# First-layer projection of a two-layer graph network: one 32-bit product, or three products of 16-bit halves

## The diff under test

The projection becomes three 16-bit products (high by high, high by low, low by high) per 128 columns of input. ScalarE normalizes each row twice, once to 16 bits and once to 32; GpSimd subtracts the one from the other; one DMA per tile, issued on ScalarE's queue, turns both halves, six tiles ahead of the product. TensorE's turns and VectorE's copy of them are gone. The weights are scaled by their largest magnitude and split once, by a sequence over VectorE, TensorE and ScalarE ahead of the first product; the copy of the result scales back. The split of the second layer's weights stays in the same stage, its subtractions set between GpSimd's row subtractions. ScalarE's loop is unrolled.

```diff
...
+ROWS = 8
...
+        NORMED = 6
...
-                sp.dma_start(w_dram[m, :, :], wsplit[:, m, :, :].rearrange("p s n -> p (s n)")).then_inc(w_out, 16)
+                sp.dma_start(w_dram[m, :, :], wsplit[m].rearrange("p s n -> p (s n)")).then_inc(w_out, 16)
...
-            pool.wait_ge(w_abs, 4)
-            nc.gpsimd.partition_all_reduce(wmax_all, wmax, P, RMAX).then_inc(w_max, 1)
-            for m in range(4):
-                pool.wait_ge(w_hi, m + 1)
-                nc.gpsimd.tensor_tensor(wsplit[:, m, 1, :], wf[:, m, :], wsplit[:, m, 0, :], ALU.subtract).then_inc(w_lo, 1)
+            pool.sem_inc(a_h_lo, 2)
+            for t in range(NT):
+                pool.wait_ge(a_h, 2 * t + 2)
+                nc.gpsimd.tensor_tensor(halves_a[:, t % ROWS, 1, :], ha[t % 2], halves_a[:, t % ROWS, 0, :], ALU.subtract).then_inc(a_h_lo, 1)
+                if t == TB * (AHEAD + 2) + NORMED - 1:
+                    pool.wait_ge(w_abs, 4)
+                    nc.gpsimd.partition_all_reduce(wmax_all, wmax, P, RMAX).then_inc(w_max, 1)
+                m = (t - TB * (AHEAD + 2) - NORMED - 1) // 2
+                if t > TB * (AHEAD + 2) + NORMED and t % 2 and m < 4:
+                    pool.wait_ge(w_hi, m + 1)
+                    nc.gpsimd.tensor_tensor(wsplit[m][:, 1, :], wf[:, m, :], wsplit[m][:, 0, :], ALU.subtract).then_inc(w_lo, 1)
...
-            def norm_a(g, j):
-                t = g * TB + j
-                if j == 0:
-                    act.wait_ge(nmr_done, g + 1)
-                act.wait_ge(a_tr, t + 1)
-                nc.scalar.activation(ha[:, j, :], nodes[:, bass.ds(t, 1), :].rearrange("p o d -> p (o d)"), ACT.Relu,
-                                     bias=nmr[:, bass.ds(t, 1)], scale=rstd[:, bass.ds(t, 1)]).then_inc(a_h, 1)
...
-            def block_a(g, more_stats, more, weights=(), at=None):
-                if more_stats:
+            def norm_a(t):
+                if t % TB == 0:
+                    act.wait_ge(nmr_done, t // TB + 1)
+                if t >= ROWS:
+                    act.wait_ge(row_in[(t - ROWS) % NORMED], 16 * ((t - ROWS) // NORMED + 1))
+                nc.scalar.activation(halves_a[:, t % ROWS, 0, :], nodes[:, t, :], ACT.Relu,
+                                     bias=nmr[:, t:t + 1], scale=rstd[:, t:t + 1]).then_inc(a_h, 1)
+                act.wait_ge(a_h_lo, t + 1)
+                nc.scalar.activation(ha[t % 2], nodes[:, t, :], ACT.Relu,
+                                     bias=nmr[:, t:t + 1], scale=rstd[:, t:t + 1]).then_inc(a_h, 1)
...
+            def turn_row(t):
...
+                act.wait_ge(a_h_lo, 2 + t + 1)
+                if t >= ROWS:
+                    act.wait_ge(a_mm, 2 + t - ROWS + 1)
+                nc.scalar.dma_start(hta[:, t % ROWS, :, :, :].rearrange("p s c n -> p (s c) n"),
+                                    halves_a[:, t % ROWS, :, :].rearrange("p s n -> p (s n)"), transpose=True).then_inc(row_in[t % NORMED], 16)
...
+            def split_w0():
+                act.wait_ge(w0_seq, 6)
+                for c in range(FC):
+                    nc.scalar.activation(w0_sb[:, c, :], w0_sb[:, c, :], ACT.Copy, scale=w0_scale).then_inc(w0_hi, 1)
+                for c in range(FC):
+                    act.wait_ge(w0_hi, c + 1)
+                    nc.scalar.copy(w0_split[:, 0, c, :], w0_sb[:, c, :]).then_inc(w0_hi, 1)
...
+            def block_a(g, weights=()):
+                if g + AHEAD < NB:
...
-                    if more:
-                        norm_a(g + 1, j)
+                    if t + NORMED < NT:
+                        norm_a(t + NORMED)
+                    if t + NORMED - 1 < NT:
+                        turn_row(t + NORMED - 1)
...
-                            nc.scalar.copy(wsplit[:, m, 0, :], wf[:, m, :]).then_inc(w_hi, 1)
+                            if m:
+                                act.wait_ge(w_lo, m)
+                            nc.scalar.copy(wsplit[m][:, 0, :], wf[:, m, :]).then_inc(w_hi, 1)
...
-                    settled(act)
-                    nc.scalar.copy(nodes[:, bass.ds(t, 1), :].rearrange("p o d -> p (o d)"), bank[2 + j % 2]).then_inc(a_mx, 1)
-                    if (at, j) in TURN_AT:
-                        turn(*TURN_AT[at, j])
+                    nc.scalar.activation(nodes[:, t, :], bank[2 + j % 2], ACT.Copy, scale=w0_over).then_inc(a_mx, 1)
+                    if (g, j) in TURN_AT:
+                        turn(*TURN_AT[g, j])
...
-            for g in range(AHEAD):
-                std_a(g)
-                if g == 0:
-                    for j in range(TB):
-                        norm_a(0, j)
-            with act.Fori(0, AHEAD + 2) as g:
-                block_a(g, True, True)
-            block_a(AHEAD + 2, True, True, (0, 1), AHEAD + 2)
-            block_a(AHEAD + 3, True, True, (2, 3), AHEAD + 3)
-            block_a(NB - 2, False, True, (), NB - 2)
...
-            block_a(NB - 1, False, False, (), NB - 1)
+            std_a(0)
+            for t in range(TB):
+                norm_a(t)
+                if t:
+                    turn_row(t - 1)
+            turn_row(TB - 1)
+            split_w0()
+            std_a(1)
+            for t in range(TB, NORMED):
+                norm_a(t)
+                if t > TB:
+                    turn_row(t - 1)
+            for g in range(NB):
+                block_a(g, {AHEAD + 2: (0, 1), AHEAD + 3: (2, 3)}.get(g, ()))
...
-            dve.sem_inc(a_ht, 2)
...
-            def copy_ha(t, j):
-                dve.wait_ge(a_tr, TB + t + 1)
-                dve.wait_ge(a_mm, t + 1)
-                nc.vector.tensor_copy(hta[:, j % 2, :, :], bank[j % 2].rearrange("p (c n) -> p c n", c=FC)).then_inc(a_ht, 1)
+            def factor_w0():
...
+                dve.wait_ge(w0_in, 16 * FC)
+                nc.vector.tensor_reduce(w0_max, w0_sb.rearrange("p (k c) n -> p k (c n)", k=2), AX.X, ALU.max,
+                                        apply_absolute_value=True).then_inc(w0_seq, 1)
+                dve.wait_ge(w0_sent, 1)
+                nc.vector.tensor_reduce(nm2_max, bank[7][0:2, 0:P], AX.X, ALU.max).then_inc(w0_seq, 1)
+                dve.wait_ge(consts_ready, CONSTS)
+                dve.wait_ge(w0_seq, 2)
+                nc.vector.tensor_scalar(nm2_two, identf[0:2, 0:2], nm2_max, None, ALU.mult).then_inc(w0_seq, 1)
+                dve.wait_ge(w0_sent, 2)
+                nc.vector.tensor_reduce(w0_top, bank[7][:, P:P + 2], AX.X, ALU.max).then_inc(w0_seq, 1)
+                dve.wait_ge(w0_seq, 4)
+                nc.vector.tensor_scalar(w0_over, w0_top, 1e-12, 1.0 / W_TOP, ALU.max, ALU.mult).then_inc(w0_seq, 1)
+                dve.wait_ge(w0_seq, 5)
+                nc.vector.reciprocal(w0_scale, w0_over).then_inc(w0_seq, 1)
...
+            def low_w0():
+                for c in range(FC):
+                    dve.wait_ge(w0_hi, FC + c + 1)
+                    nc.vector.tensor_tensor(w0_split[:, 1, c, :], w0_sb[:, c, :], w0_split[:, 0, c, :], ALU.subtract).then_inc(w0_lo, 1)
...
-                    if more or j < 2:
-                        copy_ha(t + 2, j)
...
-                    copy_ha(0, 0)
-                    copy_ha(1, 1)
+                    factor_w0()
+                    low_w0()
...
-            pe.sem_inc(a_tr, TB)
...
-            def transpose_a(t, j):
-                pe.wait_ge(a_h, t + 1)
-                pe.wait_ge(a_ht, t + 1)
-                for c in range(FC):
-                    last = nc.tensor.transpose(bank[j % 2][:, c * P:(c + 1) * P], ha[:, j % TB, c * P:(c + 1) * P], identf[:, :])
-                last.then_inc(a_tr, 1)
...
-            def block_a(g, more):
...
-                for j in range(TB):
-                    t = g * TB + j
-                    if more or j < 2:
-                        transpose_a(t + 2, j + 2)
-                    pe.wait_ge(a_ht, 2 + t + 1)
-                    pe.wait_ge(a_mx, t + 1)
-                    for c in range(FC):
-                        last = nc.tensor.matmul(bank[2 + j % 2], hta[:, j % 2, c, :], w0_sb[:, c, :], start=c == 0, stop=c == FC - 1)
-                    last.then_inc(a_mm, 1)
...
-            transpose_a(0, 0)
-            transpose_a(1, 1)
-            pe.wait_ge(w0_in, 16 * FC)
-            with pe.Fori(0, NB - 1) as g:
-                block_a(g, True)
...
-            block_a(NB - 1, False)
+            pe.wait_ge(w0_seq, 1)
+            nc.tensor.transpose(bank[7][0:2, 0:P], w0_max, identf[:, :]).then_inc(w0_sent, 1)
+            pe.wait_ge(w0_seq, 3)
+            nc.tensor.matmul(bank[7][:, P:P + 2], onesf[0:2, :], nm2_two, start=True, stop=True).then_inc(w0_sent, 1)
...
+            for t in range(NT):
+                pe.wait_ge(row_in[t % NORMED], 16 * (t // NORMED + 1))
+                pe.wait_ge(a_mx, t + 1)
+                for n, (hs, ws, c) in enumerate(PRODUCTS):
+                    if t == 0:
+                        pe.wait_ge(w0_lo, c + 1)
```

(19 more changed lines are left out.)

## What the kernel has to compute

```python
h = jnp.maximum(_layernorm(x, axis=-1), 0.0)
# layer 0
mx = jnp.einsum('nf,hfd->hnd', h, W)                  # the projection
t_j = jnp.einsum('hnd,hd->hn', mx, a_dst)
s_i = jnp.einsum('hnd,hd->hn', mx, a_origin)
logits = s_i[:, :, None] + t_j[:, None, :]
attn = jax.nn.softmax(jnp.where(adj[None] > 0, logits, neg_inf), axis=-1)
x = x + transpose(jnp.einsum('hij,hjd->hid', attn, mx))
# layer 1: the same norm, then keys, queries, values, masked softmax attention,
# the output product, and the residual
```

## Baseline

| what | read from the profile |
| --- | --- |
| TensorE, VectorE, ScalarE, GpSimd busy over the span | 98%, 69%, 61%, 63% |
| TensorE busy from 50 to 200 us | 42.52, 36.99 and 36.39 us of 50 each |
| VectorE busy in the same three stretches | 43.39, 45.27 and 45.94 us of 50 each |
| ScalarE busy in the same three stretches | 18.81, 20.34 and 16.34 us of 50 each |
| granted TensorE clock in them, and from 250 us | 0.93, 0.90, 0.86; 1.00 |
| DMA share from 20 to 50, 50 to 100, 100 to 150 us | 1.09, 0.04, 0.49 |
| two 16-bit 128x512 products with their 24-column one in the chain (L1219) | 0.44 us |
| GpSimd subtraction 128x512, 32 to 16 bits, in the second layer (L533) | 1155 ns |
| issue of one DMA turn on ScalarE's queue (L616), least, median, most | 1247, 1277, 6146 ns |
| from that issue to landing, least, median, most | 3.1, 5.3, 17.7 us |

### Its profile

How to read it: one execution, slowest core, us unless ns; L and a number is a source line. 1 busy time by engine, 2 the same in 40 slices (tenths; PEclk the granted TensorE clock), 3 DMA queues, 4 the chain that set the end, 5 groups by cost and what they waited for, 6 DMA issues and landing times.

```text
span 2853.2 us, 43023 instructions
## 1 busy us (share of the span) xinstructions
PE 2787.8 (98%) x16567; PEld 1015.2 (36%) x16583; DVE 1955.0 (69%) x2232; ACT 1745.3 (61%) x1711; POOL 1785.8 (63%) x828
## 2 busy tenths in 40 slices
PE   8789999999999999999999999999999999999999
PEld 4334444444444233333333333333333333333333
DVE  7897565542333677777867767777777776787776
ACT  2430000013332888778878878887887887888786
POOL 0200000003332799888979979988897997898797
PEclk9899999999999999999999999999999999999999
DMA  7339998763222000100100010010010001001000
GB/s 224 101 76 294 236 289 257 254 192 89 63 66 77 35 5 20 41 12 8 42 26 5 30 41 5 20 35 19 8 42 26 5 27 45 5 12 38 27 1 23
DMA packets 189837, 201.07 MB, mean 70 GB/s; under 512 B 124496, under 2 KB 140880, under 8 KB 188624
## 3 DMA queue, kind: packets, MB, share of 16 engines
q1 hardware_dynamic: 122064, 181.70, 19.6%
q10 hardware_dynamic: 67584, 16.79, 4.9%
HBM read 127.14 MB, written 46.14 MB: 61 GB/s over the span
## 4 chain that ended last, share of the span: by engine, by line
PE 69%; POOL 17%; DVE 6%; issue 4%; ACT 2%; DMA 1%; SPq 0%; DVEq 0%; POOLq 0%; ACTq 0%
PE bank L1380 20%; POOL work L564 17%; PE score L1344 16%; PE score L1219 15%; PE score L1311 6%; PE score L1358 4%; PE score L1297 3%; PE score L1364 3%; DVE work L1125 2%; ACT score L750 1%; PE bank L1389 1%; PE score L1203 1%; DVE nodes L927 1%; DVE wide L931 1%; DVE wide L813 1%
## 5 line engine op out<-in xcount | busy, mean ns | idle before, releaser
L564 POOL TENSOR_TENSOR work<-work 128x1024 f32<-128x1024 f32 x672 | 1584.2, 2357 | 186.5 <-DVE work L1125 106.0
L750 ACT ACTIVATE score<-score,small 128x1024 f32<-128x1024 f32 x1024 | 1183.1, 1175 | 309.3 <-PE score L1344 308.8
L1125 DVE TENSOR_TENSOR work<-score,wide 128x1024 f32<-128x1024 f32 x736 | 884.2, 1220 | 202.5 <-ACT score L750 173.4
L1344 PE MATMUL score<-wide 64*128 64x512 f16 x6144 | 762.7, 379 | 8.0 <-DVE work L1125 5.3
L1380 PE MATMUL bank<-work,nodes 128*64 128x512 f32 x2944 | 732.8, 602 | 0.0
L1344 PEld LDWEIGHTS score<-wide 64*128 64x128 f16 x6144 | 253.3, 94 | 679.4 <-issue 257.5
L1219 PE MATMUL score<-wide,work 128*128 128x512 f16 x2048 | 472.0, 379 | 16.8 <-DVE wide L931 13.6
L1075 DVE SCALAR_TENSOR_TENSOR work<-score,work 128x1024 f32<-128x1024 f32 x256 | 313.5, 1225 | 209.9 <-ACT score L750 208.9
L749 ACT ACTIVATE wide<-score,small 128x1024 f32<-128x1024 f32 x288 | 347.2, 1206 | 34.7 <-PE score L1358 30.8
L533 POOL TENSOR_TENSOR work<-work 128x512 f16<-128x512 f32 x32 | 37.0, 1155 | 527.1 <-ACT work L678 527.1
L1380 PE MATMUL bank<-wide,nodes 128*64 128x512 f32 x1152 | 295.6, 592 | 0.0
(11 more groups left out here) (126 smaller groups left out, 1699.7 us busy)
## 6 DMA issues: line engine op xcount, KB each, us to landing
work<-in_adj_dram SPq DMA_DIRECT2D x128, 512.0 KB, 7.2
adjt_dram<-work SPq DMA_DIRECT2D x32, 512.0 KB, 6.0
wide<-adjt_dram SPq DMA_DIRECT2D x32, 512.0 KB, 3.4
nodes<-in_x_dram SPq DMA_DIRECT2D x8, 1024.0 KB, 12.3
work<-in_x_dram SPq DMA_DIRECT2D x32, 256.0 KB, 4.7
x_dram<-nodes SPq DMA_DIRECT2D x32, 256.0 KB, 4.0
q_dram<-wide SPq DMA_DIRECT2D x32, 256.0 KB, 2.0
wide<-q_dram SPq DMA_DIRECT2D x32, 256.0 KB, 2.6
```

The costliest lines, as they stand in the source:

```text
L564: nc.gpsimd.tensor_tensor(pool_sum, pool_sum, prob[:, shared_place(k) % PB, :, :], ALU.add).then_inc(pool_added, 1)
L750: nc.scalar.activation(sc, sc, ACT.Exp, bias=neg_shift, scale=alpha).then_inc(s_exp, 1)
L1125: nc.vector.tensor_tensor(prob[:, place % PB, :, :].rearrange("p h (t n) -> p h t n", t=TB), score[at % SB][:, :, :].rearrange("p h (t n) ...
L1344: last = nc.tensor.matmul(score[buf][:, e, :], keys[rows, ks, r, kt * P:(kt + 1) * P], qs[r][rows, s, :], start=n == 0, stop=n == 2 and kt ...
```

## Forecast, written ahead of the run

VectorE was taken to set the first stage's pace from about 50 us to the reduction at 172 us. Saving 17 us and a few of waits, adding 15 to 25 us, gave 2856 us, range 2839 to 2873.

## On the chip

The edit cost 1.2% of the run time.

The kernel became slower: 2887.25 us in the median (2884.46 to 2893.09, four runs) against 2856.33 us, 30.9 us more by the medians; the ratio estimated from all executions is 1.0116 (95% interval 1.0103 to 1.0129). The profiled execution spans 2882.4 us, 29.2 us more than before. Of the four executions of one later kernel, the one with the square root moved, two whose mean granted clock was 0.94 and 0.66, where it was 0.97 to 0.99 in all others, are left out.

The account below looks back on a forecast made before the run.

Parts of the forecast that it names:

- The first result at 40 to 47 us instead of near 29 us: First stage's beginning: weights reduced, scaled and split, rows normalized twice and four turns issued delay the first product's result.
- VectorE has five or six tiles' logits, near 10 us, and the weights' split, near 8 us, still to do: First stage on VectorE: work claimed to remain because the first result comes later, near 10 us and near 8 us.
- The 32 copies of 687 ns go, 22 us, of which some 17 us lie behind 50 us: First stage on VectorE: copies of the turns vanish; 17 us counted as saved where VectorE sets the pace.
- a few us of waits: First stage: a small saving in waits, claimed besides the 17 us of VectorE's copies.
- the 15 to 25 us of the late start and of GpSimd: First stage: total time claimed to be added, set against 17 us and a few of waits saved.
- up to 10 us more: First stage: 32 GpSimd subtractions of 1.16 us hold up VectorE's products of two SBUF tiles a third of the time.
- ScalarE becomes a second limit: First stage: doubled normalization, copy and turn issue take ScalarE 3.5 us a tile, 111 us.
- near 165 us: First stage: claimed end of ScalarE's work, with weights and the adjacency's turns, little ahead of the earlier kernel's end.
- The prediction's own way to a slower time: First stage: ScalarE waits at each tile for GpSimd and the turns, stretching it 15 us, to 2870 us; slower 0.33.

## Looking back

### Why the prediction was wrong

**The measured outcome and its main cause.** The changed kernel took 2887.25 us against 2856.33 us. Its first projected tile is copied out 26.4 us later (50.3 us against 23.9 us), and the stage's last reduction starts 30.4 us later; everything behind it is as long as before (2679.7 and 2680.9 us). The late start is the main cause. About two fifths of it are shown to come from the DMA turns: ScalarE both issues them and prepares the weights, and the first four issues, put into the loading of rows and weights, held it for 1.39, 10.66, 4.18 and 2.12 us. With the loads held back, and the arithmetic of the preparation as it was, those issues took 1.3 us each, the first product started at 25.2 us instead of 37.0 us, the first copy came at 40.4 us, 9.9 us earlier, and the kernel took 2873.3 us, 14.0 us less. With the weights split ahead of the turns instead, it took 2875.4 us, and the first product then waited for the first turned tile. With the loads held back 16.5 us of the late copy stayed. By the timeline 10.0 us of them lie ahead of the first product (25.2 us against 15.2 us before), where the weights are prepared and rows normalized twice, and 6.5 us between it and its copy (15.2 us against 8.7 us), where ScalarE does other work first. No run took either away, so this part of the cause is argued and not shown.

**"The first result at 40 to 47 us instead of near 29 us."** This step, a start 11 to 18 us later, failed on both sides: it was 50.3 us instead of 23.9 us, 26.4 us later. The working behind it is not written out; the only length it names for a turn's issue is 1.28 us, about the median, though the profile before had an issue of 6.1 us and a DMA share above 1 from 20 to 50 us. The traffic was known, and no term of the sum names it.

**"VectorE has five or six tiles' logits, near 10 us, and the weights' split, near 8 us, still to do."** The delay was priced as a backlog of VectorE's work, some 18 us. In the traces it went whole into the end: of the 30.4 us by which the reduction is later, 26.4 us are the start, and 4.0 us a longer loop. Where runs brought the first copy forward by 7.7 and 9.9 us, the reduction came 11.2 and 12.8 us earlier. In all six kernels the loop of 32 tiles takes 145 to 152 us from its first copy.

**"The 32 copies of 687 ns go, 22 us, of which some 17 us lie behind 50 us."** The copies went, and the loop got no shorter: 148.4 us before, 152.4 us after. The forecast set these 17 us, and a few us of waits, against the 15 to 25 us of the late start and of GpSimd; none of the saving reached the end. VectorE is busy 130.7 us before and 118.0 us after, and idle 17.1 and 34.0 us. ScalarE stands before a coming block's square root until VectorE has its statistics, and only then normalizes a tile twice, 1.6 us where it was 0.8 us, and copies a result; VectorE and TensorE wait for that copy. With the square root put behind the copy VectorE's waits fell from 35.7 to 27.5 us and the loop to 145.4 us. So part of the saving was lost there. With the loads spread as well, the same edit left the loop as it was (149.0 us against 149.5 us): a longer wait for the second layer's weights, which that kernel loads later, took the place of the waits for copies. What the doubled normalization adds was only read from the timeline.

**GpSimd's subtractions, "up to 10 us more".** This came, at about 6 us. VectorE's 32 products of two SBUF tiles took 32.8 us before and 32.6 us after, but that sum hides it. Four of them took 1.17 or 1.18 us and two 1.63 or 1.64 us instead of 0.69 us, a packing of the adjacency took 1.64 us instead of 0.68 us, and three instructions of the statistics 0.51 or 0.52 us instead of 0.16 us: each lies beside one of the short subtractions, 5.8 us more in all. The second layer's four subtractions, of over 4 us each, held up four VectorE instructions to between 3.92 and 4.54 us before and after; of these three were products before and two after, which is why the products' sum stayed. The Trainium skill (SBUF — State Buffer, "Who interferes with whom") says that a VectorE instruction with two SBUF inputs contends with a GpSimd instruction that reads SBUF; the trace agrees, with a product of 4.08 us beside a 4.07 us subtraction. Of VectorE's instructions in this loop, 10 were lengthened by the 32 short subtractions.

**"ScalarE becomes a second limit", to end "near 165 us".** The direction was right and the form wrong. ScalarE's last copy started at 196.7 us. But in the loop of 152 us ScalarE was busy 73.3 us, and with the time in which issues held its queue 93 us: by the timeline it was not its amount of work that bound but its order: in the beginning the issues and the normalization of later tiles ahead of the first copy, in the loop the wait for the variances. The prediction's own way to a slower time, 15 us for waits at each tile, named the engine and missed the place.

### What to carry to other kernels

The engine that issued the DMAs was held here for as long as the issue took, and in the loading phase this was up to 8.5 times the median; price an early issue by the slowest rows under load, and keep it off the engine that prepares what the first result needs. Where a stage is a loop of fixed pace, ask first what delays its first turn, because here that went whole into the end, and only then what each turn saves. Work taken from a busy engine shortens a loop only if the engine it exchanges results with does not make it wait for them in turn.

### What the runs showed of the hardware that was not expected

The issue of one DMA turn of a 128x1024 16-bit tile held ScalarE's queue for 1.25 us in the median and for up to 10.66 us while rows and weights were being loaded; from issue to landing it took 3.0 us at least and 17.6 us at most. The Trainium skill (DMA: Bandwidth & Descriptors, "Issuing engines are not separate DMA queues") says that DMAs of all issuing engines run on the same 16 DMA engines, which fits the 10.66 us falling to 1.29 us once the loads were held. It also calls the time to initiate a DMA usually small beside the DMA itself; for these turns it was not, with 1.25 us of issue and 3.1 us to landing in the median.

TensorE's granted clock fell in an idle time. It stood idle from 45.0 to 51.1 us, and the next twelve products ran at a clock of 0.52, near the lower of its two levels (1.2 and 2.4 GHz); the twelve after them ran at 1.00 (timeline of the changed kernel, then the windows of an earlier stretch and of the same two, the granted clock third from the end of a row):

```profile
51.14 5.15 PE L1251 MATMUL score<-wide 128*128 128x512 f16 x12 [6.19 <-ACT nodes L642]
...
57.82 2.75 PE L1251 MATMUL score<-wide 128*128 128x512 f16 x12 [1.53 <-ACT nodes L642]
```

```profile
36.95:44.96 8.01, 8.00 (x24) 2.85 (x24) 7.19 (x18) 3.25 (x7) 0.68 (x1) 1.00 1.35 219
...
51.20:56.20 5.00, 5.00 (x12) 1.52 (x12) 2.31 (x5) 1.20 (x2) 1.15 (x1) 0.52 1.00 351
...
57.90:60.50 2.60, 2.60 (x12) 0.99 (x11) 1.69 (x3) 1.63 (x3) 1.15 (x1) 1.00 1.33 203
```

Over the whole loop the mean clock fell from 0.94 to 0.80, so that an engine relieved of work gave part of the relief back: twelve products took 2.75 us at the high clock and 5.15 us at the low one, against 3.6 us for the eight records of the 32-bit product before. The granted clock does not tell every slow stretch: from 36.95 to 44.96 us, after 20.6 us without a product, it is 1.00, and yet the 24 products there took 8.01 us, where twice 2.75 us would be 5.5 us. What held them was not settled.
